# The state layer's output in four pieces, one piece of work per attention unit, and its skip term token-major outside TensorE

### What is the reference?

```python
lam = sigmoid(log_lambda)
u_proj = einsum('btd,sd->bts', u, W_in)              # 256 states
x[t] = lam * x[t-1] + (1 - lam) * u_proj[t]          # over t
y = einsum('bts,ds->btd', xs, W_out) + u * D         # skip term u * D
x1 = layernorm(u + y)
...
x1 = x1 + gated_causal_attention(rmsnorm(x1))
return layernorm(x1_in + x1 + expert(rmsnorm(x1)))
```

### What was edited?

The plan lets one piece that needs a bank into a unit, where it let two. The piece `z` becomes `z0`, `z1`, `z2`, `z`, one token tile each, all in one bank. The product of u with a diagonal of 1 + D on TensorE goes. In its place u is loaded a second time with tokens on the partitions, GpSimd multiplies it by the row 1 + D (piece `skip`), and VectorE adds it to the bank's contents into `x1`, from which the norm is then taken, so that the bank is free after that addition. The times of the pieces in the plan are moved to fit.

```diff
+PARTIAL = ("z0", "z1", "z2")
+BANKLESS = ("skip", "norm", "gate", "keep", "scatter0", "scatter1", "scatter2", "scatter3")
-AT_C = dict(norm=0, gate=8, proj01=18, proj23=21, keep=56, rank=45, scatter0=61, scatter1=61.5, scatter2=67, scatter3=67.5)
-AT_A = dict(up0=2, up1=5, z=30, x1T=57, qkv01=61, qkv23=65, qT=88, kT=92)
+AT_C = dict(norm=0, gate=8, proj01=18, proj23=22, keep=57, rank=46, scatter0=61, scatter1=61.5, scatter2=67, scatter3=67.5)
+AT_A = dict(skip=3, up0=2, up1=7, z0=27, z1=31.5, z2=36, z=40.5, x1T=60, qkv01=65, qkv23=70, qT=92, kT=96)
-AT_A1 = dict(up0=0, up1=2, z=8, x1T=25, qkv01=28.5, qkv23=32, qT=79, kT=83)
-AT_C0 = dict(norm=3, gate=24, proj01=36, proj23=39, keep=75, rank=76, scatter0=80, scatter1=80.5, scatter2=84, scatter3=84.5)
-AT_P1 = dict(qkv01=0, qkv23=1, qT=26, kT=28)
-AT_A0 = dict(up0=30, up1=33, z=38, x1T=56, qkv01=60, qkv23=63, qT=88, kT=91)
+AT_A1 = dict(skip=2, up0=0, up1=4, z0=9, z1=14, z2=19, z=24, x1T=40, qkv01=45, qkv23=50, qT=80, kT=84)
+AT_C0 = dict(norm=3, gate=14, proj01=28, proj23=33, keep=66, rank=72, scatter0=79, scatter1=79.5, scatter2=83, scatter3=83.5)
+AT_P1 = dict(qkv01=0, qkv23=3, qT=24, kT=27)
+AT_A0 = dict(skip=32, up0=31, up1=35, z0=40, z1=44, z2=48, z=52, x1T=66, qkv01=71, qkv23=76, qT=94, kT=97)
...
-        while u + 1 < NU and (start[u] < t or sum(n not in BANKLESS for _, n in steps[u]) >= 2
+        while u + 1 < NU and (start[u] < t or sum(n not in BANKLESS for _, n in steps[u]) >= 1
...
+            def load_rows(b, c, later=0):                      # SyncE
+                src = u[later:][b, CH * c:CH * c + CH, :].rearrange("(q p) d -> p q d", p=P)
+                sp.dma_start(u_rows[:], src).then_inc(rows_loaded, 16)
...
             def body(b, prefetch):
+                sp.wait_ge(x1_kept, b * NC + 3)
+                sp.sem_inc(sp_held, 1)
+                load_rows(b, 1, 1)
                 if prefetch:
-                    sp.wait_ge(x1_kept, b * NC + 3)
-                    sp.sem_inc(sp_held, 1)
                     load_u(b, 0, 2)
...
                     sp.wait_ge(x1_kept, b * NC + 4)
                     sp.sem_inc(sp_held, 1)
+                    load_rows(b, 0, 2)
                     load_u(b, 1, 2)
...
+                if name == "skip":                             # GpSimd
+                    pool.wait_ge(rows_loaded, cc * 16 + 16)
+                    hold()
+                    nc.gpsimd.tensor_tensor(u_rows[:], u_rows[:], d_row[:].unsqueeze(1).to_broadcast([P, TQ, D]),
+                                            ALU.mult).then_inc(rows_scaled, 1)
...
                 elif name == "z":                              # VectorE
                     z = M[L[name][0]]
+                    dve.wait_ge(rows_scaled, cc + 1)
+                    dve.wait_ge(x1_kept, cc)
                     filled_bank(dve, L[name])
+                    v.tensor_tensor(x1[:], z[:].rearrange("p (q d) -> p q d", d=D), u_rows[:], ALU.add).then_inc(misc_read[L[name][0]], 1)
+                    read_bank(dve, L[name])
                     for q in range(TQ):
-                        ins = v.bn_stats(stats[:, q, :], z[:, P * q:P * q + P])
+                        ins = v.bn_stats(stats[:, q, :], x1[:, q, :])
...
-                    dve.wait_ge(x1_kept, cc)
                     for q in range(TQ):
-                        ins = v.tensor_scalar(x1[:, q, :], z[:, P * q:P * q + P], mv[:, q, 0:1], ln_rs[:, q:q + 1],
+                        ins = v.tensor_scalar(x1[:, q, :], x1[:, q, :], mv[:, q, 0:1], ln_rs[:, q:q + 1],
                                               ALU.subtract, ALU.mult)
-                    ins.then_inc(misc_read[L[name][0]], 1)
+                    ins.then_inc(x1_ready, 1)
...
-                elif name == "z":                              # TensorE
-                    for up in UPS:
-                        read_bank(pe, L[up])
-                    free_bank(pe, L[name])
-                    for q in range(TQ):
-                        tok = slice(P * q, P * q + P)
-                        for k in range(SH):
-                            mm(m[:, tok], xs[:, c, k, tok], w_out[:, k, :], start=k == 0, stop=False)
-                        ins = mm(m[:, tok], u_sb[:, c, tok], skip_diag[:], start=False, stop=True)
-                    ins.then_inc(full, 1)
+                elif name in PARTIAL + ("z",):
+                    q = (PARTIAL + ("z",)).index(name)
+                    if q == 0:
+                        for up in UPS:
+                            read_bank(pe, L[up])
+                        free_bank(pe, place)
+                    tok = slice(P * q, P * q + P)
+                    for k in range(SH):
+                        ins = mm(m[:, tok], xs[:, c, k, tok], w_out[:, k, :], start=k == 0, stop=k == SH - 1)
+                    if name == "z":
+                        ins.then_inc(full, 1)
                 elif name == "x1T":
-                    read_bank(pe, L["z"])
+                    pe.wait_ge(x1_ready, cc + 1)
```

More of the change, by code:

```diff
@@ L106 @@
 RUNS = {"A0": (1, 0), "A1": (1, 1), "C1": (-1, 1), "C0": (0, 0), "P1": (0, 1)}
-BANKLESS = ("norm", "gate", "keep", "scatter0", "scatter1", "scatter2", "scatter3")
-AT_C = dict(norm=0, gate=8, proj01=18, proj23=21, keep=56, rank=45, scatter0=61, scatter1=61.5, scatter2=67, scatter3=67.5)
-AT_A = dict(up0=2, up1=5, z=30, x1T=57, qkv01=61, qkv23=65, qT=88, kT=92)
-AT_A1 = dict(up0=0, up1=2, z=8, x1T=25, qkv01=28.5, qkv23=32, qT=79, kT=83)
-AT_C0 = dict(norm=3, gate=24, proj01=36, proj23=39, keep=75, rank=76, scatter0=80, scatter1=80.5, scatter2=84, scatter3=84.5)
-AT_P1 = dict(qkv01=0, qkv23=1, qT=26, kT=28)
-AT_A0 = dict(up0=30, up1=33, z=38, x1T=56, qkv01=60, qkv23=63, qT=88, kT=91)
+PARTIAL = ("z0", "z1", "z2")
[6 more added lines that the diff above has]
+AT_A0 = dict(skip=32, up0=31, up1=35, z0=40, z1=44, z2=48, z=52, x1T=66, qkv01=71, qkv23=76, qT=94, kT=97)
 def unit_time(unit):
@@ L142, in plan @@
     return steps
-FIRST = dict(w_in=STATE, log_lam=SH, d_col=1, ln1_col=1, qn_col=1, kn_col=1, idm=P, norm_rows=2 * HD, pick_hi=1, pick_lo=1)
+FIRST = dict(w_in=STATE, log_lam=SH, d_row=D, ln1_col=1, qn_col=1, kn_col=1, idm=P, norm_rows=2 * HD, pick_hi=1, pick_lo=1)
 SECOND = dict(w_out=SH * D, w_qkv=W4, ln2_col=1, b_qkv=W3, cos_t=NT * HD, sin_t=NT * HD)
@@ L155 @@
 UPS = ("up0", "up1")
-PRO = [("A0", n) for n in UPS] + [("A1", n) for n in UPS] + [("A0", n) for n in ("z", "x1T", "qkv01", "qkv23", "qT", "kT")] \
-    + [("A1", "z"), ("A1", "x1T")]
+PRO = [("A0", n) for n in UPS] + [("A1", n) for n in UPS] + [("A0", n) for n in ("skip",) + PARTIAL + ("z", "x1T", "qkv01", "qkv23", "qT", "kT")] \
+    + [("A1", n) for n in ("skip",) + PARTIAL + ("z", "x1T")]
 EPI = [("C1", n) for n in AT_C]
 def number(pieces):
-    return {p: j for j, p in enumerate([p for p in pieces if p[1] not in BANKLESS])}
+    return {p: j for j, p in enumerate([p for p in pieces if p[1] not in BANKLESS + PARTIAL])}
 FILLS = {"before": number(PRO), "after": number(EPI), **{k: number(sum(v, [])) for k, v in PLANS.items()}}
@@ L186, in fillings, with block_kernel @@
     return where
-def block_kernel(nc, uT, first_in, second_in, fold_in, turned_in, late_in, W1, b1, W2, b2, out):
+def block_kernel(nc, uT, u, first_in, second_in, fold_in, turned_in, late_in, W1, b1, W2, b2, out):
     with ExitStack() as ctx:
@@ L209, in block_kernel @@
         late, l = fields("late", LATE)
-        w_in, log_lam, d_col, ln1_col, qn_col, idm = (f[n] for n in ("w_in", "log_lam", "d_col", "ln1_col", "qn_col", "idm"))
+        w_in, log_lam, d_row, ln1_col, qn_col, idm = (f[n] for n in ("w_in", "log_lam", "d_row", "ln1_col", "qn_col", "idm"))
         kn_col = f["kn_col"]
@@ L224, in block_kernel @@
         one_minus_lam = sb("one_minus_lam", [P, SH])
-        skip_diag = sb("skip_diag", [P, P])
+        u_rows = sb("u_rows", [P, TQ, D])
         bound = sb("bound", [P, HD])
@@ L351, in block_kernel @@
         late_loaded = sem("late_loaded")
+        d_ready = sem("d_ready")
+        rows_loaded = sem("rows_loaded")
+        rows_scaled = sem("rows_scaled")
         w_scaled = sem("w_scaled")
@@ L368, in block_kernel @@
         x1_kept = sem("x1_kept")
+        x1_ready = sem("x1_ready")
         parts_ready = sem("parts_ready")
@@ L504, in _ @@
             sp.dma_start(first[:], first_in).then_inc(first_loaded, 16)
-            for c in range(NC):
-                load_u(0, c)
+            load_u(0, 0)
+            load_rows(0, 0)
+            load_u(0, 1)
             for dst, src in ((late, late_in), (bias_in[:, 0:2 * HID], b1), (bias_in[:, 2 * HID:], b2)):
@@ L509, in _ @@
             sp.wait_ge(x1_kept, 1)
+            load_rows(0, 1)
             load_u(1, 0)
@@ L515, in _ @@
             sp.wait_ge(x1_kept, 2)
+            load_rows(1, 0)
             load_u(1, 1)
@@ L565, in piece @@
                 span = slice(CH * c, CH * c + CH)
-                if name == "qkv23":
+                if name == "skip":
[3 more added lines that the diff above has]
```

(15 more changed lines are left out.)

### Where does the old version spend its time?

The page is one execution under the profiler, slowest core; times in us unless marked ns, Lnnn a source line. Parts: engine busy times, 40 slices in busy tenths (PEclk is TensorE's granted clock), DMA queues, the critical chain, the costliest instruction groups (busy, mean ns, idle before and its releaser), DMA issues. The chain is left out here.

```text
span 595.9 us, 11646 instructions
## 1 busy us (share of the span) xinstructions
PE 464.7 (78%) x3206; PEld 222.8 (37%) x3213; DVE 374.2 (63%) x1239; ACT 338.2 (57%) x464; POOL 184.4 (31%) x239
## 2 busy tenths in 40 slices
PE   4623786899989879998987998989995149999960
PEld 1412342344335324433533433433332126655540
DVE  7575474768766687865867785531153815767781
ACT  3200654758866676885775786769893224443430
POOL 3000431201363331335341226342115200344354
PEclk9766797989999999998999998779997559999995
DMA  3003121421031202113112102121003542232311
GB/s 115 18 0 104 62 64 64 147 82 51 27 101 60 90 29 79 51 39 112 59 53 70 54 27 80 70 74 36 1 1 104 197 127 56 77 95 80 89 54 35
DMA packets 28253, 40.73 MB, mean 68 GB/s; under 512 B 3176, under 2 KB 15656, under 8 KB 28208
## 3 DMA queue, kind: packets, MB, share of 16 engines
q1 hardware_dynamic: 24144, 32.03, 17.1%
q0 software_dynamic: 2816, 6.89, 3.5%
q10 hardware_dynamic: 1248, 1.29, 0.7%
HBM read 24.60 MB, written 15.57 MB: 67 GB/s over the span
## 5 line engine op out<-in xcount | busy, mean ns | idle before, releaser
L684 ACT ACTIVATE probs<-scores 128x1024 f32<-128x1024 f32 (+1 forms) x320 | 278.5, 941 | 109.5 <-PE scores L1219 108.1
L1238 PE MATMUL outputs<-probs,v_pad 128*32 128x512 f32 (+3 forms) x1536 | 165.3, 519 | 17.9 <-POOL probs L611 13.9
L1219 PE MATMUL scores<-qT,kT 64*128 64x512 f32 (+3 forms) x768 | 136.7, 417 | 26.6 <-ACT probs L684 15.2
L611 POOL TENSOR_SCALAR_AFFINE_SELECT probs<-probs 128x512 f32<-128x512 f32 x128 | 83.7, 667 | 236.7 <-ACT probs L684 236.5
L1219 PEld LDWEIGHTS scores<-qT,kT 64*128 64x128 f32 x768 | 65.6, 192 | 135.1 <-ACT probs L684 93.5
L649 POOL DMA_INDIRECT out<-oT,number_out x40 | 38.8, 969 | 72.9 <-DVE oT L1086 63.8
L1238 PEld LDWEIGHTS outputs<-probs,v_pad 128*32 128x32 f32 x1536 | 34.5, 111 | 64.5 <-issue 30.0
L980 DVE STREAM_TRANSPOSE oT<-outputs 128x512 f32<-128x512 f32 x32 | 22.5, 707 | 47.2 <-PE outputs L1238 43.9
L1289 PE MATMUL scores<-probs,oT 128*128 x80 | 45.7, 654 | 1.0 <-ACT oT L735 0.5
L583 POOL DMA_INDIRECT xs_rows<-routed,slot x32 | 33.6, 1050 | 16.4 <-DVE slot L937 7.9
L722 ACT ACTIVATE oT<-scores 128x256 f32<-128x256 f32 x40 | 15.4, 384 | 38.2 <-PE scores L1290 32.5
(11 more groups left out here) (180 smaller groups left out, 604.3 us busy)
## 6 DMA issues: line engine op xcount, KB each, us to landing
qT<-q_spill SPq DMA_DIRECT2D x128, 64.0 KB
stage<-xs_rows SPq DMA_DIRECT2D x42, 130.0 KB, 2.0
q_spill<-q_parts SPq DMA_DIRECT2D x16, 256.0 KB, 3.0
kT<-k_spill SPq DMA_DIRECT2D x64, 64.0 KB
stage<-in_uT SPq DMA_DIRECT2D x8, 256.0 KB, 5.0
k_spill<-k_parts SPq DMA_DIRECT2D x32, 64.0 KB
probs<-in_W SPq DMA_DIRECT2D x1, 2048.0 KB, 11.0
xs_rows<-zero_rows SPq DMA_DIRECT2D x1, 1300.0 KB, 12.7
```

The lines of the kernel that those rows point to most:

```text
L611: nc.gpsimd.affine_select(out=pr, in_=pr, pattern=[[0, GH], [1, P]], compare_op=ALU.is_ge, fill=0.0, base=0, channel_multiplier=-1).then_i ...
L684: nc.scalar.activation(dst, S2[n % 2][:, :, 0:w], ACT.Exp, scale=float(HD) ** -0.5).then_inc(scores_read, 1)
L1219: ins = mm(S2[n % 2][:, m, at:at + w], kT[rows, g, P * i:P * i + P], qT[rows, pair, g, CH * (c + 1) - w:CH * (c + 1)], start=True, stop=Tr ...
L1238: ins = mm(O[unit["out"] % 2][32 * j:32 * j + 32, CH - w:CH], v_pad[:, i, g, :], probs[:, u % PROBS, j, at:at + w], start=unit["first"], s ...
```

### How long did it take before?

| what | value |
|---|---|
| time, median of 3 executions | 599.85 us (595.65 to 600.2) |
| time of the profiled execution | 597.69 us |
| its span in the profile | 595.9 us |
| TensorE matmuls, busy | 464.7 us (78%) |
| VectorE, busy | 374.2 us (63%) |
| ScalarE, busy | 338.2 us (57%) |
| GpSimd, busy | 184.4 us (31%) |
| granted TensorE clock, mean | 0.898 of full |

### What was predicted before the run?

The prediction took TensorE to bound the attention stretch and summed 599.85 - 5.5 (skip matmuls) - 3 (smaller state pieces) + 1 (GpSimd product ahead of masks) to about 592 us, range 584 to 601.

### What happened to the run time?

Slower: a run takes 4.4% more time than it did.

The changed kernel took 625.63 us (median of 4 runs, 623.05 to 627.31) against 599.97 us for the kernel before on the same chip: a ratio of 1.0442, 95% interval 1.0377 to 1.0506. It is slower by 26 us.

What follows compares the result with a forecast made beforehand.

Steps and rivals of the forecast that it cites:

- TensorE bounds the attention stretch: Attention stretch, 140 to 240 us: TensorE bounds it, busy 89.23 of 100 us, against 73.70 for VectorE.
- VectorE and GpSimd have room: Attention stretch: VectorE, busy 73.70 of 100 us, and GpSimd, 35.35, can take the added addition and product.
- The gain of 3 us from the smaller state pieces: Attention stretch: four state outputs of about 0.45 us, not one of 2.6, return 3 of 12.7 us waited for ScalarE.
- The 5.5 us for the skip matmuls in the attention stretch: TensorE, attention stretch: removing four skip matmuls per chunk saves 0.92 us a chunk, 5.5 us for six chunks.
- I charge 1 us: GpSimd, in order: 1 us charged because a product ahead of a mask can hold the weighted sums up.
- The product ahead of a mask: GpSimd: the added 128x512 product, 1.28 us, ahead of a mask can hold up the weighted sums; 1 us charged.
- addition the sum had at nothing: VectorE: added 128x512 addition, 0.69 us, has room; in the prologue it roughly cancels the first chunk's 0.92 us gain.
- The way to the other side, 606 us: Products before diagonal masks and a delayed state, norm and projection chain outweigh the gain, near 606 us; slower by over 1%: 0.10.

### Why was the prediction wrong?

The prediction was 592 us, faster; the kernel took 625.63 us, slower by a ratio of 1.0442. The main cause is the new plan, that is the limit of one piece a unit and the order and distances of the pieces that came of it, not the moved skip term. With the plan of before put back into the changed kernel it took 603.78 us, 1.0101 of the kernel before, and with the new plan put into the kernel before it took 620.34 us, 1.0386 of it.

- That TensorE bounds the attention stretch was right. It is also the reason for the loss. TensorE works in order, so a piece that waits for VectorE stops the scores behind it. In the attention stretch its idle time rose from 46.2 to 70.4 us. Its waits for VectorE's rotated heads rose from 4.0 to 18.6 us, and 8.4 us of waits at `x1T` are new.
- "VectorE and GpSimd have room" is the step that failed. It was read from busy shares (73.70 and 35.35 of 100 us). These hardly changed (70.89 and 36.68 us), and VectorE was still late where it counted. At the end of a row VectorE had 26.5 us of work in one piece: state norm, routing, rope (the rotation and norm of the heads). TensorE waited 3.94 us for its end, where before the heads were ready 10.3 us early. The new plan puts the state's end four units later and the routing ahead of the rope, and leaves TensorE ten units from the last state piece to `qT`, where it had fifteen. In the first row, one piece a unit pushed three of the four state pieces behind an 8.56 us wait of TensorE for `kT` from DMA, during which VectorE stood idle, and the last piece into the unit right ahead of `x1T`, which then waited 4.04 us. The distances in units follow from the tables and the limit in the diff and were not counted.
- The lateness belongs to the chain, not to the piece where it shows. With `qT` and `kT` one unit later in the first half of a row and two in the second (the limit of one also moved the pieces ahead of them by a unit in two of the rows), the waits for the heads fell from 18.6 to 7.9 us and the time stayed at 624.14 us, because the scatter on GpSimd waited for the places that VectorE works out for the routed rows, and masks behind it came late. With the state pieces together in one unit the projection waited instead and the time was 633.89 us. With the old plan put back in the second half of each row alone the kernel took 615.29 us, and in the first half alone 617.86 us. How the loss divides among single pieces, and between the limit of one piece and the moved times, stays open.
- The gain of 3 us from the smaller state pieces is not shown to have come. TensorE's wait for the exponentials did fall, from 15.2 to 9.2 us, as the prediction had it. But ScalarE can also catch up while TensorE stands still for VectorE: in the slower kernel with the state pieces together that wait was 11.8 us, below 15.2 as well. Whatever came of it was paid for many times over by the distances that the smaller pieces and the limit took up.
- The 5.5 us for the skip matmuls in the attention stretch was too large. Left out of the kernel before with nothing in their place, they gave 1.9 us (596.05 us, ratio 0.9969, 0.9949 to 0.9989). The busy time fell by 2.6 us, and the granted clock of the stretch was 0.94 instead of 0.95.
- "I charge 1 us" for the moved skip work was too little. With the old plan the moved skip term was 1.0% slower than the matmuls it replaces, and nearly all the same with the GpSimd product left out (1.0073, 1.0046 to 1.0100, for 1.0101, 1.0059 to 1.0143). By the two ratios, 1.0101 with the moved term and 0.9969 with no skip term at all, the moved work costs about 8 us, an estimate. The product ahead of a mask was the wrong fear. The trace puts a part of the cost on VectorE, whose addition the sum had at nothing: the 0.65 us of it stand ahead of a transpose for which TensorE waited 2.71 us in place of 0.88. The rest stays open.
- The granted clock was not in the sum at all. In the first half of the second row (from one chunk's first `up0` matmul to the next chunk's) it was 1.00 before, 0.92 in the changed kernel and 0.91 in the changed kernel with the old plan. In the last of these TensorE was busy 46.94 us, against 43.33 before, with fewer matmuls to do.
- The way to the other side, 606 us, named the delayed chain of state, norm and projections rightly beside the masks, but priced it by 1.28 us, the time of one GpSimd product, twice in each of six chunks, not by the stalls of an in-order TensorE, and gave slower a chance of 0.10.

### What carries over to other kernels?

When a plan spreads pieces over time slots, check for every pair of producer and reader whether the slots between them hold the producer engine's whole in-order work, that of other pieces among it; busy shares don't answer this. A limit on pieces per slot also moves pieces, so print the plan that comes out, not the times that go in. And when moving a late reader gives back nothing, look for the next reader of the same chain: with `qT` later the wait for the heads fell by 10.7 us and the wait for masks rose by 7.9.

### What did the runs show of the hardware?

A stall of TensorE can cost more than its length. After TensorE stood still for 3.94 us in the changed kernel, the windows view gives its clock for the next 5.7 us, 0.51 of full (beside it the stretch ahead of VectorE's chain, at 1.00):

```profile
353.60:359.30 5.70, 5.63 (x52) 3.16 (x49) 0.04 (x2) 4.46 (x7) 3.54 (x5) 1.00 0.17 63
...
387.80:393.50 5.70, 5.67 (x27) 2.62 (x31) 3.43 (x9) 2.30 (x3) 2.10 (x3) 0.51 0.03 12
```

That is about the lower of its two levels, 1.2 of 2.4 GHz: the eight weighted-sum matmuls took 1.93 us, for 1.06 ahead of the stall. Shorter stalls did it too: those matmuls took 1.94 us after a wait of 2.71 us in the changed kernel with the old plan and after one of 1.51 us in the kernel before, but 1.06 us after one of 0.88 us. The Trainium skill, page "TensorE: Matmul & The Clock Gate", section "HAM oscillation — how this bites in real kernels", describes this pattern for a kernel that waits for DMA; here the trace agrees, with VectorE as the one waited for.

A small VectorE operation can take as long as a GpSimd operation beside it. In the kernel before (timeline):

```profile
198.50 1.29 POOL L576 TENSOR_TENSOR routed<-resid,x 128x512 f32<-128x512 f32 x1
198.58 1.22 DVE L849 TENSOR_TENSOR r<-r,ln_rs 128x4 f32<-128x4 f32 x1
```

The same four-column product takes 0.16 us at other places, as at 366.88 us in the changed kernel. The Trainium skill, page "Trainium Architecture — The Big Picture", section "What this means for kernel authors", says that the two engines share a port pair under an exclusive lock. The trace agrees: 1.22 us against 0.16, and the two operations end within 0.01 us of each other.
